# Moving the expert tile's transposes ahead of the step's first scores, and its output matmuls behind the third, in a two-layer attention and mixture-of-experts kernel

## The chip, the cores and the metric

The kernel runs on one core of a Trainium2 chip. The metric is the device time of one execution in microseconds: the median of 3 runs of the kernel before is 3217.3 us (3216.14 to 3217.78). The core's engines work side by side and meet at semaphores: TensorE (PE, matmuls and transposes; PEld is its weight load), VectorE (DVE), ScalarE (ACT), GpSimd (POOL) and SyncE (SP, which issues most DMAs).

## The reference

The input `x` is 8 batches of 1024 tokens with 256 channels. Two layers of the same shape run over it:

```python
xn = _layernorm(x)
x = x + attention(xn) + mixture_of_experts(xn)     # layer 0
xn = _layernorm(x)
x = x + attention(xn) + mixture_of_experts(xn)     # layer 1
```

Attention is causal, with 16 heads of 16 channels. The mixture chooses 2 of 8 experts for each token. In layer 0 an expert is two matmuls (256 by 256, relu between them); in layer 1 it is a single one.

## The kernel before, in words

The program is one long list of **steps**, `g`. There are 16 layer runs (`q`: 8 batches, 2 layers; runs 0, 1, 4, 5, 8, 9, 12, 13 are of layer 0), each with 48 attention **units**, and step `g` holds unit `u = g mod 48` of run `g // 48`. So 768 steps carry the span. A unit is 128 keys against up to 512 queries, for four heads: `scores(q, u, 0)` to `scores(q, u, 3)` on TensorE (L1153), each followed by an exponential on ScalarE (L730) that moves it from PSUM into SBUF. The probabilities of unit `u` meet the values in `attend` (L1217) in the next step. At the end of each step stand four matmuls for row maxima (`maxima`, L1167), which VectorE reduces (L880, L884). Units are 512, 384, 256 or 128 columns wide: runs of four steps (512, 384, 256, 128) in the first 16 units, then runs of eight (five of 512, then 384, 256, 128).

Everything else is hung into these steps at fixed places. The **expert tiles** are 128 gathered tokens each, 23 per run, one in two steps, from 9 steps ahead of the run's first unit. `turn_tokens` (L1175) transposes a tile's tokens on TensorE in odd steps, and ScalarE copies them out (`take_tokens`, L735). In layer 0 the next step does `hidden` (L1186, copied by L743), and the one after it `expert_out` (L1201, copied by `take_result`, L752); so an odd step carries both `turn_tokens` of a tile and `expert_out` of the tile before. In layer 1 `expert_out` follows in the even step directly. Further guests in the same places: transposes of x (`XT`, L1223, L763), projections of queries and keys (`PROJ`, L1297; ScalarE's L769, VectorE's L1063, and ScalarE's L774 in the step after), values (L1308, L785, L786), output projections (`Y`, L1253, L1256), the turning of a finished set's output (L759 on ScalarE, L1235 on TensorE).

Two rings of PSUM banks tie the engines together. `pst` has 3 banks (`STRING`): scores, token transposes, `hidden`, `expert_out`, x transposes and values take them in the order in which `uses()` counts them, and a use waits until ScalarE has read the use three places earlier (`st()` in the TensorE part waits for `st_read`). `pmx` has 4 banks (`MXRING`): maxima, projections, output projections and set turns, read by VectorE. Each engine goes through its own list in order, so `uses()`, the ScalarE `step` and the TensorE `step` must agree on the order.

Of the kernel before, what the change touches and what calls it, by code (L numbers as in the profile page):

```python
# [52 lines left out]
def layer(q):  # L53
    return q % (2 * LAYERS) // 2
# [72 lines left out]
def at_step(g, steps):  # L127

    keys = steps.items() if isinstance(steps, dict) else enumerate(steps)
    return [(k, run_at(g, d)) for k, d in keys if run_at(g, d) is not None]  # L130


def unit(g):
    q, u = divmod(g, NU)
    return (q, u) if 0 <= q < NR else None
# [8 lines left out]
def tile_turned(g, later=0):  # L144

    q, s = divmod(g - later - TILE0, NU)
    return (q, s // 2) if 0 <= q < NR and s % 2 == 0 and s // 2 < NTILE else None


def tile_hidden(g):  # L150
    tile = tile_turned(g, 1)
    return tile if tile and layer(tile[0]) == 0 else None


def tile_out(g, later=0):
    for stage, of in ((1, 1), (2, 0)):
        tile = tile_turned(g, stage + later)
        if tile and layer(tile[0]) == of:
            return tile
    return None  # L160
# [24 lines left out]
def uses():  # L185

    mx, st = {}, {}
    for g in range(BEGIN, NR * NU + END - NU):
        for j in range(GH):
            if unit(g):  # L190
                st["unit", *unit(g), j] = len(st)
            if j == 0:
                if tile_turned(g):
                    st["tokens", *tile_turned(g)] = len(st)
                if tile_hidden(g):
                    st["hidden", *tile_hidden(g)] = len(st)
                if tile_out(g):
                    st["out", *tile_out(g)] = len(st)
                for (c, k), q in at_step(g, XT):
                    st["xT", q, c, k] = len(st)  # L200
                for (c, n), q in at_step(g, PROJ):
                    mx["proj", q, c, n] = len(mx)
                for t, q in at_step(g, VALUES):
                    st["v", q, t] = len(st)
                for b, q in at_step(g, Y):
                    mx["y", q, b] = len(mx)
        for q, n in set_ended(g):
            mx["set", q, n] = len(mx)
        for n, q in at_step(g, TURN):
            mx["turn", q, n] = len(mx)  # L210
        for c, q in at_step(g, OT):
            for k in range(KD):
                st["oT", q, c, k] = len(st)
        for _, q in at_step(g, [GATE_ROWS]):
            mx["pos", q] = len(mx)
            mx["gateT", q] = len(mx)
        for _, q in at_step(g, [INVERSE]):
            mx["rows", q] = len(mx)
        for q, n, k in maxima_at(g):
            mx["max", q, n, k] = len(mx)  # L220
    return mx, st
# [5 lines left out]
def attention_moe_kernel(nc, A, out):  # L227
    ctx = ExitStack()
    with ctx:
# [469 lines left out]
        def _(act):  # L699
# [32 lines left out]
            def take_tokens(q, t):  # L732
                m = tile_no_of(q, t)
                ps = full("tokens", q, t)
                act.activation(xgT[:, m % 2].rearrange("p k q -> p (k q)"), ps[:, 0:KD * P],  # L735
                               ACT.Copy).then_inc(st_read, 1)
# [10 lines left out]
            def take_result(q, t):  # L747
                m = tile_no_of(q, t)
                if m >= YRING:
                    act.wait_ge(y_stored[m % YRING], 16 * (m // YRING))  # L750
                ps = full("out", q, t)
                act.activation(ys[:, m % YRING], ps[:, 0:D], ACT.Copy).then_inc(st_read, 1)  # L752
# [40 lines left out]
                act.activation(attn[:, k], ps[:], ACT.Copy).then_inc(st_read, 1)  # L793

            def step(g):
                if unit(g):
                    exponentials(*unit(g), 0)
                if tile_turned(g):
                    take_tokens(*tile_turned(g))
                for q, n in set_ended(g):  # L800
                    take_set(q, n)
                if tile_hidden(g):
                    take_hidden(*tile_hidden(g))
                if tile_out(g):
                    take_result(*tile_out(g))
                for (c, n), q in at_step(g - 1, PROJ):
                    middle_parts(q, c, n)
                for (c, k), q in at_step(g, XT):
                    take_x(q, c, k)
                for (c, n), q in at_step(g, PROJ):  # L810
                    high_parts(q, c, n)
                for t, q in at_step(g, VALUES):
                    take_values(q, t)
                for j in range(1, GH):
                    if unit(g):
                        exponentials(*unit(g), j)
                for _, q in at_step(g, [GATES + 1]):
                    if layer(q) == 1:
                        act.wait_ge(logits_ready, q // 4 * 2 + q % 2 + 1)
                        act.activation(graw[:], gs[:], ACT.Exp).then_inc(gexp_ready, 1)  # L820
                for c, q in at_step(g, OT):
                    for k in range(KD):
                        take_output(q, c, k)
# [307 lines left out]
        def _(pe):  # L1131
# [184 lines left out]
                turn(st("xT", q, c, k), xn[:, c * HT:(c + 1) * HT], k)  # L1316

            def step(g):
                for j in range(GH):
                    if unit(g):  # L1320
                        scores(*unit(g), j)
                    if j == 0:
                        if tile_turned(g):
                            turn_tokens(*tile_turned(g))
                        if tile_hidden(g):
                            hidden(*tile_hidden(g))
                        if tile_out(g):
                            expert_out(*tile_out(g))
                        for (c, k), q in at_step(g, XT):
                            turn_x(q, c, k)  # L1330
                        for (c, n), q in at_step(g, PROJ):
                            project(q, c, n)
                        for t, q in at_step(g, VALUES):
                            values(q, t)
                        for b, q in at_step(g, Y):
                            project_output(q, b)
                for q, n in set_ended(g):
                    turn_set(q, n)
                for n, q in at_step(g, TURN):
                    turn_maxima(q, n)  # L1340
                for c, q in at_step(g, OT):
                    turn_output(q, c)
                for _, q in at_step(g, [GATE_ROWS]):
                    find_places(q)
                    turn_gates(q)
                for _, q in at_step(g, [INVERSE]):
                    find_rows(q)
                if unit(g - 1):
                    attend(*unit(g - 1))
                for piece in maxima_at(g):  # L1350
                    maxima(*piece)
# [48 lines left out]
```

## Time and profile before

| what | value |
|---|---|
| median of 3 runs | 3217.3 us |
| the profiled execution | 3216.14 us, span 3214.4 us |
| granted TensorE clock, mean of the span | 0.991 of full speed |
| TensorE busy | 2937.2 us, 91% |
| VectorE busy | 2356.3 us, 73% |
| ScalarE busy | 1957.0 us, 61% |
| GpSimd busy | 1193.4 us, 37% |

Matmuls are pipelined: the next starts before the last has drained, so a merged row of several matmuls can hide a wait of some tenths of a microsecond, and start times tell more than busy times. "Idle before" names the engine's wait just ahead of an instruction and who ended it.

### The profile page before, as it was taken

The page shows a single profiled execution, that of the slowest core. Times are in us where ns is not written, and L with a number is a line of the kernel's source. Part 1 is how long each engine was busy: PE and PEld are TensorE (multiplying, and loading weights), DVE is VectorE, ACT ScalarE, POOL GpSimd, SP SyncE. Part 2 cuts the span into 40 slices and gives each one's busy share as a digit, 9 for nine tenths or more (in the row PEclk, how much of TensorE's full clock was granted, in tenths as well). Part 3 has the DMA queues.
Part 4 walks back from the last instruction along what each step waited for, and adds up shares of the span by engine and source line. Part 5 has one row for each costly group of instructions (what it writes and reads, how often), then busy time and mean ns, then how long its engine had stood idle before and what let it go on. Part 6 is the DMA issues. An engine that isn't in the chain of part 4 may idle for free.

```text
span 3214.4 us, 63266 instructions
## 1 busy us (share of the span) xinstructions
PE 2937.2 (91%) x19312; PEld 1433.1 (45%) x19312; DVE 2356.3 (73%) x7520; ACT 1957.0 (61%) x4954; POOL 1193.4 (37%) x1426
## 2 busy tenths in 40 slices
PE   5899999999999999999999999999999999999997
PEld 3444544344454454434445454443434545444343
DVE  6676678777767777778776777777777677787774
ACT  2566666566666666656566666666656666666655
POOL 3324234252422525335242342434425243252523
PEclk8999999999999999999999999999999999999998
DMA  4766444363554545345364554534536454454532
GB/s 138 208 177 197 127 145 151 105 182 112 173 167 136 175 136 156 122 119 175 110 201 141 153 159 139 163 112 139 163 112 203 137 169 152 126 155 112 169 114 62
DMA packets 308112, 473.33 MB, mean 147 GB/s; under 512 B 59616, under 2 KB 192448, under 8 KB 305728
## 3 DMA queue, kind: packets, MB, share of 16 engines
q1 hardware_dynamic: 268160, 379.51, 38.4%
q0 software_dynamic: 29952, 81.83, 9.6%
q10 hardware_dynamic: 9664, 7.93, 0.9%
q8 instruction: 159, 2.61, 0.3%
q14 instruction: 177, 1.45, 0.2%
HBM read 344.19 MB, written 130.03 MB: 148 GB/s over the span
## 4 chain that ended last, share of the span: by engine, by line
PE 71%; ACT 12%; DVE 10%; issue 4%; SPq 1%; DMA 1%; POOL 0%; ACTq 0%; DVEq 0%; POOLq 0%
PE po L1217 17%; PE pst L1153 12%; PE pmx L1167 10%; PE pst L1201 8%; PE pmx L1297 6%; PE pst L1186 5%; PE pmx L1256 3%; PE pst L1308 3%; DVE rmax L880 3%; ACT ys L752 2%; DVE pmx L884 2%; ACT probs L730 2%; PE pmx L1235 2%; ACT hT L743 2%; ACT v L785 1%
## 5 line engine op out<-in xcount | busy, mean ns | idle before, releaser
L730 ACT ACTIVATE probs<-pst 128x512 f32<-128x512 f32 (+3 forms) x3072 | 1346.2, 499 | 787.6 <-PE pst L1153 761.5
L627 POOL TENSOR_SCALAR_AFFINE_SELECT probs<-probs 128x512 f32<-128x512 f32 x512 | 327.6, 640 | 1546.8 <-ACT probs L730 1545.6
L880 DVE TENSOR_REDUCE rmax<-pmx 128x1 f32<-128x512 f32 x1024 | 634.4, 682 | 165.6 <-PE pmx L1167 164.3
L1153 PE MATMUL pst<-qs,k_first 128*128 128x512 bf16 (+7 forms) x2048 | 623.7, 345 | 108.5 <-ACT probs L730 21.3
L884 DVE CUSTOM_DVE_ANT_0 pmx<-pmx,mask,rmax 128x128 f32<-128x128 f32 (+3 forms) x1024 | 505.0, 555 | 213.6 <-PE pmx L1167 211.5
L1217 PE MATMUL po<-probs,v 128*32 128x512 f32 (+3 forms) x6144 | 658.2, 500 | 3.4 <-POOL probs L627 3.4
L884 DVE CUSTOM_DVE_ANT_0 pmx<-pmx,mask 128x128 f32<-128x128 f32 (+3 forms) x1024 | 471.4, 522 | 164.2 <-PE pmx L1167 155.8
L1153 PEld LDWEIGHTS pst<-qs,k_first 98*128 98x128 bf16 (+1 forms) x2048 | 197.4, 97 | 523.4 <-issue 126.5
L600 POOL DMA_INDIRECT xg<-xn_rows,rows_of x368 | 360.8, 980 | 105.8 <-issue 32.4
L1167 PE MATMUL pmx<-k_first,qs 64*128 64x512 bf16 (+3 forms) x2048 | 322.5, 346 | 19.1 <-DVE rest L1063 11.9
L614 POOL DMA_INDIRECT yk<-y_slots,slot x256 | 243.3, 950 | 141.4 <-DVE x L1041 70.9
L1153 PE MATMUL pst<-qs,k_second 98*128 98x512 bf16 (+7 forms) x1024 | 258.9, 305 | 36.8 <-ACT probs L730 8.8
L884 DVE DVE_READ_ACCUMULATOR2_ANT rmax<- 128x1 f32 x2048 | 288.5, 141 | 0.1
L1167 PEld LDWEIGHTS pmx<-k_first,qs 64*128 64x128 bf16 x2048 | 82.1, 94 | 388.6 <-issue 209.5
L1297 PE MATMUL pmx<-xnT,wqk 128*128 128x512 f32 x512 | 247.4, 607 | 4.4 <-DVE rmax L884 4.4
L633 POOL TENSOR_TENSOR parts<-rest,parts 128x512 bf16<-128x512 f32 x128 | 149.2, 1165 | 194.9 <-ACT parts L774 194.9
L752 ACT ACTIVATE ys<-pst 128x256 f32<-128x256 f32 x368 | 142.3, 387 | 112.3 <-PE pst L1201 100.2
L1153 PEld LDWEIGHTS pst<-qs,k_second 98*128 98x128 bf16 (+1 forms) x1024 | 96.8, 97 | 239.1 <-ACT probs L730 80.1
L1186 PE MATMUL pst<-xgT,wt 128*128 128x128 f32 x1472 | 196.3, 276 | 1.5 <-DMA wt<-in_b 1.5
L1186 PEld LDWEIGHTS pst<-xgT,wt 128*128 128x128 f32 x1472 | 192.0, 194 | 6.0 <-DMA wt<-in_b 2.5
L1201 PE MATMUL pst<-wt,hT 128*128 128x256 f32 x736 | 193.0, 384 | 0.0
L1201 PE MATMUL pst<-wt,xgT 128*128 128x256 f32 x736 | 191.2, 382 | 0.0
(148 smaller groups left out, 3314.0 us busy)
## 6 DMA issues: line engine op xcount, KB each, us to landing
wt<-w_tiles SPq DMA_DIRECT2D x161, 513.0 KB
qk_parts<-parts SPq DMA_DIRECT2D x128, 384.0 KB, 3.7
qs<-qk_parts SPq DMA_DIRECT2D x768, 64.0 KB
y_slots<-ys SPq DMA_DIRECT2D x368, 128.0 KB
wt<-w_tiles SPq DMA_DIRECT2D x184, 256.0 KB
k_first<-qk_parts SPq DMA_DIRECT2D x384, 64.0 KB, 2.3
k_second<-qk_parts SPq DMA_DIRECT2D x384, 64.0 KB
xn_rows<-xn SPq DMA_DIRECT2D x16, 1024.0 KB, 4.9
```

The lines of the kernel that those rows point to most:

```text
L600: pool.indirect_dma_start(out=xg[:, m % XRING], out_offset=None, in_=xn_dram[q % 2], in_offset=bass.IndirectOffsetOnAxis(ap=rows_of[:, q % ...
L614: pool.indirect_dma_start(out=yk[:, m % GRING], out_offset=None, in_=y_dram[q % 2], in_offset=bass.IndirectOffsetOnAxis(ap=slot[:, q % 2, ...
L627: pool.affine_select(out=tri, in_=tri, compare_op=ALU.is_ge, fill=0.0, base=0, pattern=[[0, GH], [1, P]], channel_multiplier=-1).then_inc( ...
L730: act.activation(probs[:, u % 2, j, 0:w], ps[:, 0:w], ACT.Exp, scale=DH ** -0.5).then_inc(st_read, 1)
L880: dve.tensor_reduce(rmax0[:, col:col + 1], src, AX_X, ALU.max).then_inc(mx_read, 1)
L884: dve.tensor_tensor_reduce(out=src, in0=src, in1=mask[:, BANK - (b - a):BANK], op0=ALU.add, op1=ALU.max, scale=1.0, scalar=rmax0[:, col:co ...
L1153: pe.matmul(ps[:, 0:w], keys[0:rows, j, k % HT * P:(k % HT + 1) * P], qs[0:rows, set_no(q, n) % QRING, j, a:a + w], start=True, stop=True) ...
L1167: pe.matmul(bk[:, 0:b - a], qs[main, set_no(q, n) % QRING, j, t % HT * P:(t % HT + 1) * P], keys[main, j, 0:b - a], start=True, stop=True) ...
L1186: mm = pe.matmul(ps[:, j * P:(j + 1) * P], wt[:, m % WRING, a:a + P], xgT[:, m % 2, k], start=(k == 0), stop=(k == KD - 1))
L1201: mm = pe.matmul(ps[:, 0:D], src[:, m % 2, k], wt[:, m % WRING, a:a + D], start=(k == 0), stop=(k == KD - 1))
L1217: mm = pe.matmul(po[HS * j:HS * (j + 1), BANK - w:BANK], v[:, q % 2, k, col:col + HS], probs[:, u % 2, j, 0:w], start=(k == 0), stop=(u in ...
L1297: mm = pe.matmul(ps[:], wqk[l][:, m, k, tile * P:(tile + 1) * P], xnT[:, k, c * BANK:(c + 1) * BANK], start=(k == 0), stop=(k == KD - 1))
```

## The change

On TensorE and ScalarE and in the ring's count, `turn_tokens` and `take_tokens` move from behind the first score (or exponential) to the very start of the step, and `expert_out` and `take_result` move from there to just ahead of the fourth. `hidden` stays. Nothing is added or removed: 184 tiles of each layer do the same work in another order.

```diff
     for g in range(BEGIN, NR * NU + END - NU):
+        if tile_turned(g):
+            st["tokens", *tile_turned(g)] = len(st)
         for j in range(GH):
+            if j == 3 and tile_out(g):
+                st["out", *tile_out(g)] = len(st)
             if unit(g):
                 st["unit", *unit(g), j] = len(st)
             if j == 0:
-                if tile_turned(g):
-                    st["tokens", *tile_turned(g)] = len(st)
                 if tile_hidden(g):
                     st["hidden", *tile_hidden(g)] = len(st)
-                if tile_out(g):
-                    st["out", *tile_out(g)] = len(st)
...
             def step(g):                                  # ScalarE
+                if tile_turned(g):
+                    take_tokens(*tile_turned(g))
                 if unit(g):
                     exponentials(*unit(g), 0)
-                if tile_turned(g):
-                    take_tokens(*tile_turned(g))
                 for q, n in set_ended(g):
                     take_set(q, n)
                 if tile_hidden(g):
                     take_hidden(*tile_hidden(g))
-                if tile_out(g):
-                    take_result(*tile_out(g))
...
                 for j in range(1, GH):
+                    if j == 3 and tile_out(g):
+                        take_result(*tile_out(g))
                     if unit(g):
                         exponentials(*unit(g), j)
...
             def step(g):                                  # TensorE
+                if tile_turned(g):
+                    turn_tokens(*tile_turned(g))
                 for j in range(GH):
+                    if j == 3 and tile_out(g):
+                        expert_out(*tile_out(g))
                     if unit(g):
                         scores(*unit(g), j)
                     if j == 0:
-                        if tile_turned(g):
-                            turn_tokens(*tile_turned(g))
                         if tile_hidden(g):
                             hidden(*tile_hidden(g))
-                        if tile_out(g):
-                            expert_out(*tile_out(g))
```

TensorE, run 2 (layer 1), an even step with `expert_out` (wt,xgT) and 512-wide scores, before; `pst0` to `pst2` are the banks of the ring:

```order
2040 L1153 MATMUL pst0<-qs,k_first 128x512 [waits st_read]
2041 L1201 MATMUL pst1<-wt,xgT 128x256 [waits st_read,wt_loaded1]
2042 L1201 MATMUL pst1<-wt,xgT 128x256
2043 L1153 MATMUL pst2<-qs,k_first 128x512 [waits st_read]
2044 L1153 MATMUL pst0<-qs,k_first 128x512 [waits st_read]
2045 L1153 MATMUL pst1<-qs,k_first 128x512 [waits st_read]
2046 L1217 MATMUL po<-probs,v 32x512 [waits st_read]
```

The same place of the changed kernel:

```order
2040 L1153 MATMUL pst0<-qs,k_first 128x512 [waits st_read]
2041 L1153 MATMUL pst1<-qs,k_first 128x512 [waits st_read]
2042 L1153 MATMUL pst2<-qs,k_first 128x512 [waits st_read]
2043 L1201 MATMUL pst0<-wt,xgT 128x256 [waits st_read,wt_loaded1]
2044 L1201 MATMUL pst0<-wt,xgT 128x256
2045 L1153 MATMUL pst1<-qs,k_first 128x512 [waits st_read]
2046 L1217 MATMUL po<-probs,v 32x512 [waits st_read]
```

`expert_out` now takes the bank of the step's own first score, three matmuls after it; before, it took the bank of a score of the step before, and the last score took the bank of `expert_out`.

ScalarE, run 1 (layer 0), an odd step after a projection step (xgT: tokens' copy; oraw: the finished set; ys: the expert's result; parts: the projection's middle part), before:

```order
212 L730 ACTIVATE probs<-pst 128x512 [waits st_full,probs_used]
213 L735 ACTIVATE xgT<-pst 128x256 [waits st_full]
214 L759 ACTIVATE oraw<-po 128x512 [waits mx_full,probs_used]
215 L752 ACTIVATE ys<-pst 128x256 [waits st_full,y_stored1]
216 L774 ACTIVATE parts<-rest 128x512 [waits mx_read]
217 L730 ACTIVATE probs<-pst 128x512 [waits st_full] x3
```

The same step of the changed kernel:

```order
224 L735 ACTIVATE xgT<-pst 128x256 [waits st_full]
225 L730 ACTIVATE probs<-pst 128x512 [waits st_full,probs_used]
226 L759 ACTIVATE oraw<-po 128x512 [waits mx_full,probs_used]
227 L774 ACTIVATE parts<-rest 128x512 [waits mx_read]
228 L730 ACTIVATE probs<-pst 128x512 [waits st_full] x2
229 L752 ACTIVATE ys<-pst 128x256 [waits st_full,y_stored1]
230 L730 ACTIVATE probs<-pst 128x512 [waits st_full]
```

The result's copy now stands behind the third exponential, and the tokens' copy ahead of the first.

## Rows read from the trace of the kernel before

**Rows 1.** Page, part 1: busy us, share of the span, instructions.

```profile
PE 2937.2 (91%) x19312; PEld 1433.1 (45%) x19312; DVE 2356.3 (73%) x7520; ACT 1957.0 (61%) x4954; POOL 1193.4 (37%) x1426
```

**Rows 2.** Waits: who <- for whom: us in total, times, longest.

```profile
PEld pst L1153 <- ACT probs L730: 192.1, 556, 0.9
PEld pst L1153 <- ACT ys L752: 118.7, 221, 0.7
...
PE pst L1153 <- ACT ys L752: 23.7, 84, 0.4
```

**Rows 3.** TensorE's timeline, run 6 (layer 1), units 34, 35: start, us, instruction [idle before].

```profile
1417.57 0.39 PE L1153 MATMUL pst<-qs,k_first 98*128 98x512 bf16 x1
1417.80 1.03 PE L1201 MATMUL pst<-wt,xgT 128*128 128x256 f32 x4
1418.67 1.09 PE L1153 MATMUL pst<-qs,k_first 98*128 98x512 bf16 x3
1419.68 1.07 PE L1217 MATMUL po<-probs,v 128*32 128x512 f32 x8
...
1421.06 0.39 PE L1153 MATMUL pst<-qs,k_first 98*128 98x512 bf16 x1
1421.29 0.38 PE L1175 MATMUL pst<-ident,xg 128*128 128x128 f32 x2
1421.51 0.38 PE L1153 MATMUL pst<-qs,k_first 98*128 98x512 bf16 x1
1422.20 0.66 PE L1153 MATMUL pst<-qs,k_first 128*128 128x512 bf16 x2 [0.31 <-ACT probs L730]
```

**Rows 4.** ScalarE's timeline in the same two steps.

```profile
1418.06 0.60 ACT L730 ACTIVATE probs<-pst 128x512 f32<-128x512 f32 x1 [0.92 <-PE pst L1153]
1418.93 0.38 ACT L752 ACTIVATE ys<-pst 128x256 f32<-128x256 f32 x1 [0.27 <-PE pst L1201]
1419.21 1.57 ACT L730 ACTIVATE probs<-pst 128x512 f32<-128x512 f32 x3
1421.55 0.60 ACT L730 ACTIVATE probs<-pst 128x512 f32<-128x512 f32 x1 [0.77 <-PE pst L1153]
1422.04 0.38 ACT L735 ACTIVATE xgT<-pst 128x256 f32<-128x256 f32 x1
```

**Rows 5.** Timeline, run 4 (layer 0), unit 35, which began at 1027.39.

```profile
1027.62 0.38 PE L1175 MATMUL pst<-ident,xg 128*128 128x128 f32 x2
...
1029.40 0.10 PEld L1153 LDWEIGHTS pst<-qs,k_first 128*128 128x128 bf16 x1 [0.50 <-ACT ys L752]
1029.72 0.16 PEld L1217 LDWEIGHTS po<-probs,v 128*32 128x32 f32 x8 [0.23 <-issue]
```

**Rows 6.** ScalarE's timeline, run 4, unit 33, which began at 1018.92, after a projection.

```profile
1020.17 0.60 ACT L759 ACTIVATE oraw<-po 128x512 f32<-128x512 f32 x1
1020.64 0.40 ACT L752 ACTIVATE ys<-pst 128x256 f32<-128x256 f32 x1
1020.91 0.65 ACT L774 ACTIVATE parts<-rest 128x512 bf16<-128x512 f32 x1
1021.43 1.59 ACT L730 ACTIVATE probs<-pst 128x512 f32<-128x512 f32 x3
```

**Rows 7.** TensorE's timeline, run 6, units 38 (no tile) and 46 (`expert_out`).

```profile
1431.38 0.28 PE L1153 MATMUL pst<-qs,k_second 98*128 98x256 bf16 x1
1431.96 1.95 PE L1297 MATMUL pmx<-xnT,wqk 128*128 128x512 f32 x4 [0.29 <-DVE rmax L884]
...
1460.52 0.28 PE L1153 MATMUL pst<-qs,k_second 98*128 98x256 bf16 x1
1461.50 1.88 PE L1297 MATMUL pmx<-xnT,wqk 128*128 128x512 f32 x4
```

**Rows 8.** TensorE's timeline, run 6, unit 5: the output projection behind `turn_tokens` alone.

```profile
1296.13 0.27 PE L1253 MATMUL pmx<-wbias,gateT 96*128 96x256 bf16 x1 [0.23 <-DVE rmax L880]
```

**Rows 9.** TensorE's timeline, run 5, unit 25: its last maxima matmul.

```profile
1190.14 0.33 PE L1167 MATMUL pmx<-k_second,qs 64*128 64x384 bf16 x1 [0.93 <-DVE otok L1021]
```

**Rows 10.** Stretches of run 6, units 29 and 30: length, busy us (count) by engine, clock, DMA.

```profile
1393.00:1396.20 3.20, 1.49 (x10) 0.56 (x6) 3.02 (x7) 1.92 (x5) 1.06 (x2) 0.96 0.37 102
1396.20:1399.60 3.40, 3.31 (x15) 0.70 (x16) 2.18 (x8) 0.00 (x0) 0.96 (x2) 0.54 0.49 136
```

## The prediction

> **What bounds the kernel now.** I read the page's busy shares first: TensorE is busy for 91% of the span, VectorE for 73%, ScalarE for 61% [rows 1]. TensorE's own list, with its waits, is therefore the time. Then the waits: the scores' weight loads stood 118.7 us for the expert result's copy (221 times) and their matmuls another 23.7 us; 192.1 us for exponentials [rows 2]. A load's idle time overstates what is lost, since a matmul may still be running beside it. So I took single steps from the timeline and read start times.
>
> In a plain layer 1 step with `expert_out` and 512-wide scores [rows 3, 4], with the step's start as zero: score 0 at 0, `expert_out` at 0.23, score 1 at 1.10. The result's copy starts at 1.36 and lasts 0.38; score 3, which needs that bank, can go 0.05 later, at 1.79. Without a wait it would have gone at 1.54 (1.10 and two scores of 0.22). So 0.25 is lost. In the token step that follows, score 2 needs the bank of score 0: it stands at 1.14 (1422.20 less 1421.06), which is exactly score 0's exponential: start 0.49, length 0.60, 0.05 for the semaphore. These two readings are the whole case: a bank is not free before 1.14 after a 512-wide score has started, and `expert_out` (0.87 from its start to the next) is the piece of work that now covers that time.
>
> **The change, part by part.** No instruction is added or removed; what moves is 368 token transposes and 368 `expert_out`s, with their copies. DMAs keep their order (SP's and POOL's lists do not change), and a tile's tokens are asked for four steps ahead, so 0.23 us earlier costs nothing; if that cover were gone, the transposes would show a wait for a DMA. The sum uses durations of the profiled execution (3216.14 us, 1.2 below the median of 3217.3). Counts come from the program's loops: 23 tiles a run, at fixed places, for 8 runs of each layer.
>
> *Layer 1, plain 512-wide `expert_out` steps.* Now scores 0, 1, 2 go at 0, 0.22, 0.45, then `expert_out` wants score 0's bank at 0.67 and gets it at 1.14; score 3 goes 0.87 later at 2.01, and its bank (score 1's, exponential done at 0.98 + 0.60) is no limit. Against 1.79: +0.22. Seven such steps a run: 56 x 0.22 = 12.3 us. The wait for the copy is gone, but a longer one for an exponential has taken its place.
>
> *Layer 0, plain 512-wide steps with both.* The transposes start at 0 and end at 0.38 [rows 5], their copy runs from 0.47, the first exponential follows 0.27 later at 0.74 (the instruction behind a copy of 0.38 starts 0.27 to 0.28 after it, 1418.93 to 1419.21 [rows 4]) and frees its bank at 1.39. Score 2 goes at 0.89 (token bank), `expert_out` at 1.39, score 3 at 2.26; before it was 2.01 (1029.40 less 1027.39 [rows 5]). +0.25, 23 such steps: 5.8 us.
>
> *Layer 0, the step behind a projection.* Here ScalarE also has the set's output and the projection's middle part to copy, and both now stand ahead of exponential 1, whose bank score 3 needs. From 0.74: 0.49 (exponential), 0.47 and 0.52 (the two copies [rows 6]) give 2.22 for exponential 1, 2.87 for score 3; before, it waited for the result's copy, 1020.64 + 0.40 + 0.05 = 1021.09, which is 2.17 into the step [rows 6]. I take +0.68 in 15 steps with 512 columns, 10.2 us, and, chained the same way with the shorter exponentials, +0.49 in 8 with 384, 3.9 us. The step with an x transpose (unit 17, 8 times): `expert_out` waits for that copy, +0.50, 4.0 us.
>
> *Token steps of layer 1.* At 512 columns nothing changes (score 3 at 1.39 against 1.41). At 128 the exponential used to be ahead of the tokens' copy and is now behind it: +0.13, 31 times, 4.0 us. Layer 0's 128-wide steps lose 0.06 on the mean in 39 places, 2.4 us; value and x-transpose steps of both layers 0.00 to 0.11, together 4 us.
>
> *Projection steps of layer 1.* `expert_out` used to stand between score 0 and the projection. The projection's bank comes free when VectorE has read the first maxima of the step before; without a tile the projection starts 0.58 into the step, 0.29 of it idle, with `expert_out` ahead of it at 0.98 without a wait [rows 7]. So 0.86 is moved but only 0.40 of it shortens the way; what comes earlier then (ScalarE's and VectorE's split, on which the last maxima matmul waited some 0.3) is a gain, and score 3 now also waits behind ScalarE's split copy, 0.1. Bounds per step: -0.4 (all of that gained) to +0.5. The places are different in width and VectorE's backlog; worked one by one, they are between -0.04 and +0.42, and 0.8 a run: 6.6 us.
>
> *Output projections.* The same mechanism: a token step without `expert_out` shows the bank 0.23 late [rows 8]. Three places a run in layer 0 and one in layer 1 lose that cover: 32 x 0.23 = 7.4 us.
>
> *Where nothing is paid.* In unit 25 the last maxima matmul stands 0.93 for VectorE [rows 9]; VectorE's chain there was started a step earlier, so TensorE may be late by that much. Units 25, 29, 30 and most 384-wide steps with a maxima turn are left out for it.
>
> The sum: 12.3 + 5.8 + 10.2 + 3.9 + 4.0 + 4.0 + 2.4 + 4.0 + 6.6 + 7.4 = 60.6 us, so 3216.1 + 60.6 = 3277 us.
>
> How `expert_out` starts after being held is not in these rows: it never waits for a bank today. After a hold a score's load and matmul start together [rows 5]; if the 0.2 long load of `expert_out` must be finished first, each of some 190 held ones costs up to 0.1 or 0.2 more, 19 to 38 us; I take nothing and keep it for the upper end. The Trainium skill bears on this: its page TensorE: Matmul & The Clock Gate, in the section on what each phase of a matmul is for, says that TensorE pulls weight loads ahead of matmuls in flight. By that rule the load would be hidden and the sum stays; but the rows show a load that itself stands for the semaphore (0.50, to 1029.40 [rows 5]), so here the trace does not bear out that a load passes its own wait.
>
> **The rivals.** *Absorbed (3252 us).* VectorE's ring of four banks takes up the late steps: a step that is late lets VectorE catch up, and waits like that of rows 9 shrink by as much. For it: VectorE waits show in many steps with 128 and 384 columns. Against it: the 512-wide plain steps show no wait for VectorE. Then only the plain and the behind-a-projection terms are paid: 12.3 + 5.8 + 10.2 + 3.9 + 4.0 = 36.
>
> *Faster (3155 us).* One mechanism: the result's copy is off the way. If ScalarE were through exponential 0 before TensorE has issued score 2, `expert_out` would start unheld, all waits for that copy would go, and nothing would come in their place: about 0.25 in 120 wide steps and 0.6 in 50 narrow ones, 60 us. The point from which it decides is an exponential done within 0.67 of score 0; 1.14 is read at 512 columns, and at 128 the difference nearly closes. Against it stands that every wide step would have to break it.
>
> *More than forecast (3300 us).* The held 32-bit load above, or the clock: in a stretch in which TensorE was busy for only 1.49 of 3.20 us the clock was still 0.96, in the stretch behind it 0.54 [rows 10], the lower of the two levels (1.2 instead of 2.4 GHz) for nearly all of it; 0.46 of 3.40 is about 1.5 us lost, and one more such place in each of 16 runs is 24 us.
>
> *No change (3217 us).* ScalarE's copies overlap better than I chain them, and the new wait just equals the old.
>
> **How the numbers follow.** The forecast has 0.60, absorbed 0.19, more than forecast 0.11, no change 0.04, faster 0.06. The likeliest is 3277, with 3262 to 3292 of its own; the range runs from under the absorbed case to the upper one, 3240 to 3300. No change means within 0.2%, 6 us, about what a measurement here can tell. Slower 0.90, same 0.04, faster 0.06.
>
> **What would show it.** In the changed profile the scores' waits for the result's copy (142 us in two rows) should almost vanish, and TensorE's `expert_out`, which never waited, should show a wait for exponentials: 0.4 to 0.5 each in wide layer 1 steps, which grow from 3.49 (1421.06 less 1417.57) to 3.71. Score 3 in layer 0 behind a projection should wait for an exponential. Projections and output projections of TensorE should show waits for VectorE's maxima that are several times today's. It would be wrong if `expert_out` starts without a wait in wide steps, or if plain wide steps keep their length; the size would be wrong if VectorE's waits shrink by tens of microseconds, or the mean granted clock falls.

## The result and the profile after

The changed kernel takes 3330.3 us (median of 4 runs, 3328.9 to 3331.6) against 3216.8 us (3216.1 to 3217.8) before: a ratio of 1.035, 95% interval 1.0335 to 1.037. It is slower by 113.4 us where 61 were forecast, and above the range's upper end of 3300. The direction and the wait that appears are those of the prediction; the size is nearly twice it.

The profile after, part 1 of the page, columns as in [rows 1]:

```profile
PE 3002.3 (90%) x19312; PEld 1423.6 (43%) x19312; DVE 2366.8 (71%) x7520; ACT 1950.8 (59%) x4954; POOL 1190.8 (36%) x1426
```

The waits that answer to [rows 2]:

```profile
PEld pst L1153 <- ACT xgT L735: 119.3, 241, 0.5
PEld pst L1153 <- ACT probs L730: 113.1, 288, 1.0
...
PEld pst L1201 <- issue: 95.2, 125, 0.9
...
PE pst L1201 <- ACT probs L730: 44.8, 136, 0.4
PEld pst L1201 <- ACT probs L730: 38.3, 86, 0.8
```

The scores' waits for the result's copy (142 us in [rows 2]) are gone from the list, and `expert_out` now waits for exponentials. Before, its only row in the list of waits was this one:

```profile
PEld pst L1201 <- ACT probs L730: 1.0, 6, 0.2
```

One row of the changed kernel deserves a second look: 95.2 us of its weight load's idle time are put down to "issue", that is, to nothing the profile shows.

The step of [rows 3, 4] in the changed kernel (run 6, layer 1, unit 34, which begins at 1465.63), TensorE's timeline:

```profile
1465.63 0.82 PE L1153 MATMUL pst<-qs,k_first 98*128 98x512 bf16 x3
1466.86 1.10 PE L1201 MATMUL pst<-wt,xgT 128*128 128x256 f32 x4 [0.41 <-ACT probs L730]
1467.80 0.38 PE L1153 MATMUL pst<-qs,k_first 128*128 128x512 bf16 x1
1468.11 1.06 PE L1217 MATMUL po<-probs,v 128*32 128x512 f32 x8
```

The weight load of `expert_out` in it:

```profile
1466.83 0.73 PEld L1201 LDWEIGHTS pst<-wt,xgT 128*128 128x128 f32 x4 [0.87 <-issue]
```

And ScalarE's first three exponentials:

```profile
1466.12 1.58 ACT L730 ACTIVATE probs<-pst 128x512 f32<-128x512 f32 x3 [0.92 <-PE pst L1153]
```

With the step's start as zero, `expert_out` begins at 1.23 and score 3 at 2.17. The prediction had 1.14 and 2.01, the kernel before had score 3 at 1.79. So the hold costs 0.38 here and not 0.22. The chain that ended last shows the first piece (start, us, what):

```profile
1466.12 0.61 ACT probs L730
1466.73 0.14 issue
1466.86 1.10 PE pst L1201 x4
```

Exponential 0 ends at 1466.73, and then nothing runs for 0.14. In the rows of before a score that was held began 0.05 after its releaser. The second piece is in the length: 0.94 from `expert_out`'s start to the next score, where [rows 3] show 0.87.

From the two traces I took the length of 756 steps in each kernel, compared each step with the same one of the other kernel, and sorted the differences by kind of step. They add up to 117.2 us, the stretch ahead of the first step is 1.9 shorter, and the spans differ by 115.0 (3329.4 less 3214.4).

| kind of step | steps | predicted us | measured us |
|---|---|---|---|
| layer 1, plain 512 | 56 | 12.3 | 25.8 (0.37 each in the median) |
| layer 0, plain 512 | 23 | 5.8 | 9.4 (0.41) |
| layer 0, behind a projection | 15 + 8 | 14.1 | 14.7 (0.72, 0.53) |
| layer 0, x transpose (unit 17) | 8 | 4.0 | 5.4 (0.67) |
| layer 0, 128 wide | 39 | 2.4 | 9.2 (0.24) |
| tokens alone, 128 wide | 71 | 4.0 | 7.4 |
| values and transposes, both layers | 80 | 4.0 | 12.6 |
| layer 1, projections | 56 | 6.6 | 11.5 (0.21) |
| output projections | 32 | 7.4 | 9.1 |
| left out: layer 0 units 9, 25, 29, 45 | 31 | 0 | 5.7 (0.18, -0.04, 0.30, 0.28) |
| left out: layer 1 unit 4 | 8 | 0 | 2.8 (0.36) |
| all others | | 0 | 3.7 (3.1 of it in layer 1's unit 25, 0.44 in seven of eight runs) |

The plain steps of both layers, the step with an x transpose and layer 0's 128-wide steps, all with a held `expert_out`, are over their terms by 0.15 to 0.18 a step. That points to a fixed price per hold, not to a wrong chain in one place. The steps behind a projection are over by 0.04 only.

### The profile page after: what moved, and what is told of

Same layout as the page of the kernel before. It is cut to its first block, busy times and chain, and to the rows that moved or that the text cites. A ratio compares the mean times of both kernels' runs of the same rounds, so it can differ in the third digit from the quotient of the medians.

```text
span 3329.4 us, 63266 instructions
## 1 busy us (share of the span) xinstructions
PE 3002.3 (90%) x19312; PEld 1423.6 (43%) x19312; DVE 2366.8 (71%) x7520; ACT 1950.8 (59%) x4954; POOL 1190.8 (36%) x1426
## 4 chain that ended last, share of the span: by engine, by line
PE 70%; ACT 13%; DVE 10%; issue 5%; POOL 1%; DMA 0%; SPq 0%; ACTq 0%; DVEq 0%; POOLq 0%
PE po L1217 16%; PE pst L1201 10%; PE pmx L1167 10%; PE pst L1153 9%; PE pmx L1297 6%; PE pst L1186 5%; ACT probs L730 4%; PE pmx L1256 3%; PE pst L1175 3%; DVE rmax L880 3%; PE pst L1308 3%; DVE pmx L884 2%; ACT xgT L735 2%; PE pmx L1235 2%; ACT hT L743 2%
## 5 line engine op out<-in xcount | busy, mean ns | idle before, releaser
L730 ACT ACTIVATE probs<-pst 128x512 f32<-128x512 f32 (+3 forms) x3072 | 1361.0, 496 | 594.4 <-PE pst L1153 582.2
L1153 PE MATMUL pst<-qs,k_first 128*128 128x512 bf16 (+7 forms) x2048 | 613.5, 344 | 79.8 <-ACT hT L743 19.6
L1167 PE MATMUL pmx<-k_first,qs 64*128 64x512 bf16 (+3 forms) x2048 | 313.4, 345 | 12.7 <-DVE rest L1063 7.1
L735 ACT ACTIVATE xgT<-pst 128x256 f32<-128x256 f32 x368 | 141.3, 384 | 279.8 <-PE pst L1175 275.2
L1153 PE MATMUL pst<-qs,k_second 98*128 98x512 bf16 (+7 forms) x1024 | 251.2, 303 | 31.3 <-ACT xgT L735 10.9
L1201 PE MATMUL pst<-wt,xgT 128*128 128x256 f32 x736 | 201.1, 396 | 44.3 <-ACT probs L730 32.6
L1201 PE MATMUL pst<-wt,hT 128*128 128x256 f32 x736 | 201.7, 396 | 37.1 <-ACT probs L730 12.2
L1217 PEld LDWEIGHTS po<-probs,v 128*32 128x32 f32 x6144 | 121.2, 108 | 173.1 <-issue 114.2
```

The costliest lines, as they stand in the source:

```text
L730: act.activation(probs[:, u % 2, j, 0:w], ps[:, 0:w], ACT.Exp, scale=DH ** -0.5).then_inc(st_read, 1)
L1153: pe.matmul(ps[:, 0:w], keys[0:rows, j, k % HT * P:(k % HT + 1) * P], qs[0:rows, set_no(q, n) % QRING, j, a:a + w], start=True, stop=True) ...
L1167: pe.matmul(bk[:, 0:b - a], qs[main, set_no(q, n) % QRING, j, t % HT * P:(t % HT + 1) * P], keys[main, j, 0:b - a], start=True, stop=True) ...
L1201: mm = pe.matmul(ps[:, 0:D], src[:, m % 2, k], wt[:, m % WRING, a:a + D], start=(k == 0), stop=(k == KD - 1))
L1217: mm = pe.matmul(po[HS * j:HS * (j + 1), BANK - w:BANK], v[:, q % 2, k, col:col + HS], probs[:, u % 2, j, 0:w], start=(k == 0), stop=(u in ...
```

## The experiments

Theory H: ring and chain are as forecast, and a held `expert_out` costs about 0.15 us more. The rivals stand in the expectations, each with its number. Theory W came later, and says where the late start comes from.

**Each half alone.** First only `expert_out` is moved:

```diff
             def step(g):                                  # TensorE; ScalarE and uses() alike
-                if tile_turned(g):
-                    turn_tokens(*tile_turned(g))
                 for j in range(GH):
                     if j == 3 and tile_out(g):
                         expert_out(*tile_out(g))
                     if unit(g):
                         scores(*unit(g), j)
                     if j == 0:
+                        if tile_turned(g):
+                            turn_tokens(*tile_turned(g))
```

> Only expert_out and its copy are moved (ahead of the fourth score); the token transposes stay behind the first score. Theory H (held 32-bit matmul): whenever expert_out has to wait for a bank that an exponential still holds, it costs the hold and a fixed 0.15 us more, because its own 0.2 us weight load starts only when the hold ends; then nearly the whole loss is here: plain 512-wide layer 1 steps 3.86 us as in the changed kernel (3.49 before), total 3329 less some 9 us for the token steps = 3320 us. Rival P (the sum on record, no fixed cost; the other half of the loss comes from the moved transposes): plain layer 1 steps 3.71, total about 3270 us.

Measured: 3320.6 us (ratio 1.032, 1.030 to 1.034). Plain layer 1 steps are 0.37 longer, plain layer 0 steps 0.42, those behind a projection 0.72, as in the full change.

Then only `turn_tokens` is moved, with `expert_out` left behind score 0 (against the changed kernel; ScalarE and `uses()` alike):

```diff
                 for j in range(GH):
-                    if j == 3 and tile_out(g):
-                        expert_out(*tile_out(g))
                     if unit(g):
                         scores(*unit(g), j)
                     if j == 0:
                         if tile_hidden(g):
                             hidden(*tile_hidden(g))
+                        if tile_out(g):
+                            expert_out(*tile_out(g))
```

> Only the token transposes and their copy are moved (to the start of the step); expert_out stays behind the first score. Theory H: no expert_out is held, so only the 128-wide token steps of layer 1 pay, about 0.1 us each in 71 places: 3224 us (+7), between 3218 and 3232. Rival P: the moved transposes carry the half of the loss that the sum missed: 3265 to 3275 us.

Measured: 3234.0 us (ratio 1.005, 1.0035 to 1.007; the profiled execution 3228.6). That is 2 us above the range I gave, and far below the rival's. Its own trace gives +0.15 in the 128-wide steps with tokens alone that follow a projection (units 39 and 47), 0.10 or less in the others, and nothing in plain layer 1 steps. 104 us and 17 us beside 113 for both: the halves nearly add up, and most lies in `expert_out`.

**Another place for it.** In layer 1 of the changed kernel `expert_out` goes ahead of the third score; layer 0 stays (ScalarE and `uses()` alike):

```diff
+def out_place(g):
+    return 2 if layer(tile_out(g)[0]) == 1 else 3
...
-                    if j == 3 and tile_out(g):
+                    if tile_out(g) and j == out_place(g):
                         expert_out(*tile_out(g))
```

> The changed kernel, but layer 1's expert_out goes ahead of the third score instead of the fourth: its bank is then one that was left in the step before, so it is never held by the step's own exponential. Theory H: score 3 of a plain 512-wide layer 1 step is bound by exponential 1 (0.98 + 0.60 + 0.05 = 1.63 after the first score), step 3.33 us (3.86 in the changed kernel, 3.49 before), and the total is 3329 less 29 for 55 such steps and some 10 for steps with values and x transposes = 3290 us. Rival Q (it is the place behind several scores that costs, for instance weight loads that can no longer be pulled ahead, held or not): those steps stay above 3.7 and the total above 3310 us.

Measured: 3273.7 us (3269.8 and 3277.7; ratio 1.0174). It gives back 56.5 us by one place in the ring. There `expert_out` takes the bank of the previous step's last score, which is long free. Its row of the page's groups (busy, mean ns of one | idle before):

```profile
L1205 PE MATMUL pst<-wt,xgT 128*128 128x256 f32 x736 | 192.3, 383 | 1.8 <-ACT probs L734 1.2
```

TensorE's timeline of a plain step, which begins at 1443.38:

```profile
1443.38 0.60 PE L1157 MATMUL pst<-qs,k_first 98*128 98x512 bf16 x2
1443.82 1.03 PE L1205 MATMUL pst<-wt,xgT 128*128 128x256 f32 x4
1444.69 0.71 PE L1157 MATMUL pst<-qs,k_first 128*128 128x512 bf16 x2
```

`expert_out` starts at 0.44 without a wait and takes 0.87; score 3 goes at 1.63, and the step is 3.32 long, against 3.85 with the change and 3.49 before. I had expected 3290: the plain steps gave back 29 us as expected, but the layer 1 steps with values and transposes 17 where I had counted 10, and other layer 1 steps with `expert_out` (unit 4, and plain ones of 256 columns) some 10 more.

**A version from this.** The kernel before, with the third place only where it pays: in plain layer 1 steps and in all steps with values. The places that call it, in `uses()`, ScalarE and TensorE, are not shown.

```diff
+def out_place(g):
+    if unit(g) is None:
+        return 0
+    if at_step(g, VALUES):
+        return 2
+    alone = not (at_step(g, XT) or at_step(g, PROJ) or at_step(g, Y))
+    return 2 if alone and layer(tile_out(g)[0]) == 1 else 0
```

> The kernel before with one difference: expert_out stands ahead of the third score in plain layer 1 steps and in all steps with values (both layers), where the bank it takes there is free; elsewhere as before. Theory H: neither a hold by an exponential nor the wait for the result's copy is left there: -0.16 us in 56 plain steps (9 us), -0.2 to -0.5 in steps with values (10 us in each layer): 3187 us, between 3178 and 3200. Rival R (what the result's copy no longer costs comes back elsewhere, on VectorE or on ScalarE): 3210 to 3220 us.

Measured: 3184.3 us (3183.3 to 3186.3), ratio 0.9895 (0.988 to 0.991): 1% faster than the kernel before and 4.4% faster than the changed one. Its waits for the result's copy:

```profile
PEld pst L1167 <- ACT ys L764: 72.3, 138, 0.7
...
PE pst L1167 <- ACT ys L764: 19.9, 72, 0.4
```

[Rows 2] have 118.7 and 23.7 there: what is left is in the steps in which the place was not changed, layer 0's with tokens above all.

**What a hold costs.** If the exponential is the releaser, a shorter one must bring `expert_out` forward. In this kernel exponential 0 covers 128 columns only (the other columns of that head's probabilities are left out and stay zero):

```diff
+                w = min(w, P) if j == 0 else w
                 act.activation(probs[:, u % 2, j, 0:w], ps[:, 0:w], ACT.Exp
```

> The changed kernel, where the first exponential of each unit works on 128 columns only (the other columns of that head's probabilities stay zero, so this part of the computation is left out). It frees its bank 0.32 us earlier in 512-wide steps: expert_out is held in layer 1 from 0.67 to 0.82 instead of 1.14. Theory H: the fixed 0.15 stays with the short hold: score 3 at 0.82 + 0.87 + 0.15 = 1.84, plain 512-wide layer 1 step 3.54 us (3.86 in the changed kernel). Rival S (the extra is in proportion to the hold, 0.15 of 0.47, so 0.05 here): 3.44 us.

Measured (one run): 3282.6 us. TensorE's timeline of one that begins at 1448.11:

```profile
1448.11 0.60 PE L1155 MATMUL pst<-qs,k_first 98*128 98x512 bf16 x2
1449.01 1.10 PE L1203 MATMUL pst<-wt,xgT 128*128 128x256 f32 x4 [0.30 <-ACT probs L732]
1449.95 0.38 PE L1155 MATMUL pst<-qs,k_first 128*128 128x512 bf16 x1
```

`expert_out` starts at 0.90 now and not at 1.23, score 3 at 1.84 and not at 2.17: the hold is the exponential. The step is 3.53 where a fixed price gave 3.54 and one in proportion to the hold 3.44. That `expert_out` starts 0.145 behind it, and takes 0.94, is as before.

Then the same work with 16-bit operands (the upper halves of `expert_out`'s 32-bit operands, so its result is that of rounded inputs):

```diff
-                    mm = pe.matmul(ps[:, 0:D], src[:, m % 2, k], wt[:, m % WRING, a:a + D],
+                    mm = pe.matmul(ps[:, 0:D], src[:, m % 2, k].bitcast(BF16)[:, 1::2],
+                                   wt[:, m % WRING, a:a + D].bitcast(BF16)[:, 1::2],
```

> The changed kernel with expert_out's operands read as bf16 (upper halves of the same 32-bit numbers), so that its weight load is 0.1 instead of 0.2 us and its matmuls single passes; precision is lost, nothing else is left out. Theory H: in plain 512-wide layer 1 steps the held expert_out starts 0.05 after the first exponential's end, as held scores do, instead of 0.14, and the two matmuls take 0.22 plus at most 0.1 to the fourth score's turn, which then waits for exponential 1. Rival T (the late start is the ring's wait or its second wait for the weights' DMA, whatever the type): the start stays at 0.14.

Measured (one run): 3220.9 us. The first exponential of the step that begins at 1448.33 starts at 1448.81 and is 0.60 long, so ends at 1449.41:

```profile
1448.33 0.82 PE L1153 MATMUL pst<-qs,k_first 98*128 98x512 bf16 x3
1449.55 0.39 PE L1201 MATMUL pst<-wt,xgT 128*128 128x256 bf16 x2 [0.41 <-ACT probs L730]
```

A 16-bit `expert_out` is late by the same 0.14. Only the lengthening goes: its matmuls, two now where there were four, take 0.40 to the next score. This run's mean granted clock was 0.980, so its time says less than its steps. My reading that a held 32-bit load makes the late start is wrong; the form of the operands has nothing to do with it.

**One wait or two.** What does have to do with it? I sorted all instructions of TensorE that were held for ScalarE or VectorE by the time from the releaser's end to their start. There are two values and almost nothing between. Held scores: 0.055, in every kernel so far. `expert_out`: 0.144, 280 times after the change. But the trace of before had cases too: the transposes of the output (L1223), 31 times 0.144, and projections, 15 times 0.146. And it had `expert_out` itself, against what I had read: 45 times in layer 0 (units 1, 9, 17, 25, 33 and 41) its bank was still held by the last exponential of the step before. Run 4's unit 33, the step of [rows 6], before the change: the exponential, then `expert_out`'s first matmul and, from a narrower window, its second:

```profile
1018.67 0.62 ACT L730 ACTIVATE probs<-pst 128x512 f32<-128x512 f32 x1
1019.43 1.10 PE L1201 MATMUL pst<-wt,hT 128*128 128x256 f32 x4
...
1019.72 0.38 PE L1201 MATMUL pst<-wt,hT 128*128 128x256 f32 x1
```

It starts 0.14 behind the exponential, and its second matmul 0.29 behind its first, as all 45 do; where it is not held, that second piece is 0.22. The matmuls of the tokens' transposes were still running for most of that time, and the list of waits leaves out idle times under 0.15, so only six of these holds appear in it, as 1.0 us in all. What all these share is another wait in the code ahead of the one that holds them (the turns of a set's output also have two waits, but the first one holds: 0.054): `expert_out` waits for its source's copy and (layer 1) its weights, and then for the bank; a score waits for the bank alone. In the trace a record of a semaphore instruction stands between: at 1466.754, lasting 0.051, with the load at 1466.830. Where a score is held there is none. Theory W: the second wait is an instruction of its own, and if it is the one that holds, what follows starts 0.09 later.

The changed kernel with the bank's wait alone (it includes the copy's; the weights' wait stands at the step's start):

```diff
             def expert_out(q, t):
-                if layer(q) == 0:
-                    pe.wait_ge(st_read, st_done("hidden", q, t))
-                else:
-                    pe.wait_ge(wt_loaded[m % WRING], wt_count(m))
-                    pe.wait_ge(st_read, st_done("tokens", q, t))
+                source = st_done("hidden" if layer(q) == 0 else "tokens", q, t)
+                if ST["out", q, t] - STRING + 1 < source:
+                    pe.wait_ge(st_read, source)
                 ps = st("out", q, t)
...
             def step(g):
+                if tile_out(g) and layer(tile_out(g)[0]) == 1:
+                    m = tile_no_of(*tile_out(g))
+                    pe.wait_ge(wt_loaded[m % WRING], wt_count(m))
```

> The changed kernel, but expert_out waits for its bank alone: the wait for the tokens' or the hidden layer's copy, which the bank's wait includes, is dropped, and the wait for the weights stands at the start of the step. What it tests: in the trace of the changed kernel every held expert_out (some 280) starts 0.144 behind the end of the ScalarE instruction that frees its bank, a held score 0.055 behind it. Theory W (an instruction with a second wait ahead of it starts 0.09 later once the last one comes): expert_out starts 0.055 behind, a plain layer 1 step goes from 3.85 to 3.76 us, and the time from 3330 to about 3305 (280 x 0.09 = 25; 3302 to 3312). Rival F (it belongs to the matmul's form or its operands): still 0.144, 3.85, and 3330 (3326 to 3334).

Measured: 3317.6 us (3313.7 to 3324.3), ratio 1.0315 (1.030 to 1.033). The step that begins at 1461.72:

```profile
1461.72 0.82 PE L1153 MATMUL pst<-qs,k_first 98*128 98x512 bf16 x3
1462.86 1.13 PE L1199 MATMUL pst<-wt,xgT 128*128 128x256 f32 x4 [0.31 <-ACT probs L730]
1463.83 0.38 PE L1153 MATMUL pst<-qs,k_first 128*128 128x512 bf16 x1
```

Its weight load:

```profile
1462.86 0.73 PEld L1199 LDWEIGHTS pst<-wt,xgT 128*128 128x128 f32 x4 [0.81 <-ACT probs L730]
```

All 258 held ones start 0.053 behind the releaser, the load's idle time is now put down to the exponential and no longer to "issue", and `expert_out` is at 1.14, where the prediction had it. But the step is 3.79 and not 3.76: load and first matmul now start together, and from there to the next matmul it takes 0.32 instead of 0.29. So the second wait costs 0.06 net, some 16 us by the count of holds; 12.7 us are measured, and the time lies more than 5 us above the range I gave.

The same waits in another order, the bank's first:

```diff
+                ps = st("out", q, t)
                 if layer(q) == 0:
                     pe.wait_ge(st_read, st_done("hidden", q, t))
                 else:
                     pe.wait_ge(wt_loaded[m % WRING], wt_count(m))
                     pe.wait_ge(st_read, st_done("tokens", q, t))
-                ps = st("out", q, t)
```

> The changed kernel, with expert_out's waits in another order: the one for the bank first, the others (already reached) behind it. Theory W in its plain form (any second wait costs 0.09 in a held instruction): still 0.144, 3330. Theory W2 (only the last wait in the list is dear, since the ones ahead of it stand alone and let the loads be prepared): the turn of a set's output, which has two waits and is held by the first, starts 0.054 behind in the trace of before, so 0.055 here, and 3305 (3302 to 3312). Rival F: 0.144 and 3330.

Measured: 3314.1 us (3310.0 to 3316.0), ratio 1.030 (1.028 to 1.032). 0.053 behind the releaser, step 3.79: the same as with one wait. The time is 2 us above the range given for it, for the same reason. It is not the number of waits but which of them holds: the first in the list is cheap, the last is dear. W2 stands, W's plain form falls. A hold by a wait in the middle of a list was not measured.

And the price put on an instruction that did not have it, the kernel before with an always reached wait ahead of each score's own:

```diff
+                need(pe, st_read, ST["unit", q, u, j] - STRING - 3)
                 ps = st("unit", q, u, j)
```

> The kernel before, with a second wait ahead of each score, for the same semaphore at an older count, which is always reached by then. Theory W: held scores (650 of them in the trace) start 0.145 instead of 0.055 behind what frees their bank; 650 x 0.09 = 59 us, of which a part is taken up by waits for VectorE: 3255 to 3280. Rival F: 3217 (3213 to 3222), still 0.055.

Measured: 3244.9 us (3244.2 to 3246.2), ratio 1.009 (1.007 to 1.010). A plain layer 1 step, begins at 1428.35:

```profile
1428.35 0.39 PE L1154 MATMUL pst<-qs,k_first 98*128 98x512 bf16 x1
1428.58 1.03 PE L1202 MATMUL pst<-wt,xgT 128*128 128x256 f32 x4
1429.44 0.60 PE L1154 MATMUL pst<-qs,k_first 98*128 98x512 bf16 x2
1430.23 0.38 PE L1154 MATMUL pst<-qs,k_first 128*128 128x512 bf16 x1 [0.19 <-ACT ys L752]
```

Score 3 goes at 1.88 where it went at 1.79; all of the 682 held scores start 0.144 behind. A step with one of them is 0.07 to 0.08 longer. 682 x 0.075 would be 51; 28 are paid. Layer 1's projection steps and the output projections of both layers did not grow at all; TensorE waits for VectorE there anyway, which is my reading of the rest. The range I gave, 3255 to 3280, allowed too little for it: the time is 10 us below its lower end.

## Why the prediction was right in its direction and wrong in its size

**What bounds the kernel** held. TensorE's list is the time, and both readings it called the whole case hold: the bank is free 1.14 after a 512-wide score's start (shown by the one-wait kernel, where `expert_out` starts at exactly 1.14), and a shorter exponential moves it by 0.33.

**The waits' exchange** held: the scores' waits for the copy vanished, `expert_out` waits 0.41 in wide layer 1 steps, and plain layer 1 steps grew. The prediction had 3.49 to 3.71; they are 3.85.

**The step that failed** is the sentence on how `expert_out` starts after a hold: "each of some 190 held ones costs up to 0.1 or 0.2 more, 19 to 38 us; I take nothing and keep it for the upper end." The term is 0.09 for the start and 0.07 for the first matmul, 0.16 a hold, and there are 280 holds, 45 us gross. In the table the kinds with a held `expert_out` are over their terms by 38 us of the missing 57 (without the clock's 5); where the chain ran through ScalarE behind a projection it was right (0.72 for 0.68; the prediction's own 2.87 and 2.17 give 0.70). The kernels with one wait or the bank's wait first took 13 and 16 us of this away; the rest, the later second matmul, is read from the traces; of the runs only the 16-bit kernel bears on it, where it is gone (0.114 held and not held). The step had two faults. The price was taken at zero because `expert_out` "never waits for a bank today". That is false: 45 of them do in the trace of before, unit 33 of [rows 6] among them, and show both pieces of the price. [Rows 7] also show another 32-bit operand pair held: the projection of unit 38, four matmuls in 1.95 behind a wait, those of unit 46 in 1.88 without one. That 0.07 stood in the rows. And VectorE's result that released it ended at 1431.82 in the same trace, 0.14 ahead of its start at 1431.96, not 0.05. The count of 190 was short because steps "where nothing is paid", with values and transposes, and of 128 columns hold it too; the bank is wanted in them all.

The cause that the prediction gave for that term, a 32-bit load that must be finished first, fits the 0.07 alone. It is not the cause of the late start: with 16-bit operands the start is as late. The Trainium skill's page TensorE: Matmul & The Clock Gate, in its section on what each phase is for, has weight loads pulled ahead of matmuls in flight; that the load stands for the semaphore with its matmul, as the prediction read from [rows 5], holds in every kernel here. What bore on the size is told by the Trainium skill's page Perfetto Trace Analysis, section Identifying Dependency Chains: an instruction that waits on several engines may have semaphore instructions with the further conditions put ahead of it. The trace agrees (the record at 1466.754, 0.051 long, and 0.144 instead of 0.055).

**Projections of layer 1** were forecast at 6.6 and cost 11.5. Held projections went from 15 to 64, all of the two-wait kind; 49 x 0.16 is 8 us at most, which covers the difference.

**Output projections** (9.1 for 7.4) and **128-wide token steps** (7.4 for 4.0) have the sign and the order of size. The second counted 31 steps; of the 71, units 39 and 47 pay 0.15, unit 23 pays 0.21, the others 0.11 or less, and unit 7 nothing.

**Where nothing is paid** held for layer 0's unit 25, the step of [rows 9]: -0.04 in seven of eight runs. It was wrong for units 9, 29 and 45 of layer 0 (0.18, 0.30, 0.28) and for unit 25 of layer 1 (0.44 in seven). Why VectorE's slack does not take these up is not shown.

**The rivals.** Absorbed (3252) is out: no kind of step in the table pays less than its term. Faster (3155) is out. More than forecast was nearest and was given 0.11; its held load is the smaller piece of the price above. Of its other half, the clock, there is something: the mean granted clock of the span went from 0.991 to 0.990, and the plain layer 1 steps' sum is 5.4 above 55 x 0.37, from unit 26 of four runs. In one of them `expert_out` takes 2.05 where it takes 1.10 elsewhere, behind a wait of 1.80 for VectorE:

```profile
614.84 0.33 PE L1167 MATMUL pmx<-k_second,qs 64*128 64x384 bf16 x1 [1.80 <-DVE otok L1021]
...
616.34 2.05 PE L1201 MATMUL pst<-wt,xgT 128*128 128x256 f32 x4 [0.41 <-ACT probs L730]
```

The stretch around it, columns as in [rows 10]:

```profile
614.00:619.00 5.00, 3.75 (x13) 1.84 (x17) 4.66 (x22) 2.09 (x5) 0.95 (x1) 0.69 0.88 243
```

A mean clock of 0.69 puts more than half of it at the lower of the two levels (1.2 instead of 2.4 GHz). In all four of these steps the granted clock is 0.66 to 0.69; in the same step of the other four layer 1 runs, and of all eight before the change, it is 1.00. The longer wait ahead (1.80, before 1.34) cannot be the whole reason: three of the steps at full clock have it too. Why these four fell is open. Together: 38 for held `expert_out`s, 5 for held projections, 5 for the clock, 9 in small pieces (the token steps, output projections, and those called "all others") of which I tested none by itself.

## What to carry to other kernels

Before a guest in a ring of buffers is moved, count three uses back from its new place: that read, not the one it seems to follow, decides when it goes, and a piece of independent work is worth most where its own buffer is long free and it covers a buffer that is not. Price a hold with the start after it, from any held instruction of the same kind in the trace, and never at nothing because this one was not yet held. Look for such an instruction by its start time and the pieces behind it, since short holds do not appear in a list of waits. Where an instruction has several waits, name the one that will come last first in the code.

## What the runs showed of the hardware

- TensorE starts 0.055 us after the end of the instruction that releases it if the first wait in the program's order holds it, and 0.144 after if the last of several does, the same for 16 and 32 bits and for loads of scores, experts, projections and transposes. The net price is 0.06 to 0.08, since the first matmul gets through 0.03 or 0.01 sooner.
- In layer 1's `expert_out` the two are told apart by the weight load's row: idle time "<-issue" beside a matmul's "<-ACT" (123 of them after the change) goes with a start 0.144 behind. The sign can be missing: in layer 0, where both waits are for ScalarE, all but one of the loads' idle times over 0.15 name ScalarE, though the start is as late, and so it is in the kernel with two waits a score.
- A held 32-bit `expert_out` takes 0.29 or 0.32 from its first matmul to its second, an unheld one 0.22: after a hold the first load isn't hidden. With 16-bit operands it is 0.114 after a hold and without one.
- The waits of the outputs' transposes, the projections and layer 0's `expert_out` are of the dear kind in the kernel that is fastest here as well: 27, 15 and some 45 holds, by an estimate from the net price 6 us at most. It was not tried.
